# Values and state without padding, the state product on 64-row tiles and the state update on 64-column tiles, in a chunked recurrent block

**Profiler page.** How to read it: one execution, slowest core, us unless ns; L and a number is a source line. 1 busy time by engine, 2 the same in 40 slices (tenths; PEclk the granted TensorE clock), 3 DMA queues, 4 the chain that set the end, 5 groups by cost and what they waited for, 6 DMA issues and landing times.

```text
span 1865.3 us, 37270 instructions
## 1 busy us (share of the span) xinstructions
PE 1704.0 (91%) x12664; PEld 1529.8 (82%) x12664; DVE 1491.5 (80%) x3301; ACT 738.7 (40%) x1825; POOL 1060.6 (57%) x1382
## 2 busy tenths in 40 slices
PE   7899999899999999999999999989899999999996
PEld 4788888888888888888888888888788888888885
DVE  4687877888887787888888887788888788888784
ACT  3444334444434444434444434444434343434441
POOL 6256455666554656455566554666555556555654
PEclk9999999999999999999999999999999999999998
DMA  7000000000000000000000000000000000000000
GB/s 212 7 10 13 8 6 11 11 8 11 8 6 11 11 8 11 8 6 11 11 10 9 9 6 10 11 8 11 8 6 11 11 11 8 10 5 10 12 4 10
DMA packets 26377, 26.72 MB, mean 14 GB/s; under 512 B 4320, under 2 KB 22624, under 8 KB 26352
## 3 DMA queue, kind: packets, MB, share of 16 engines
q1 hardware_dynamic: 23888, 26.39, 4.5%
q10 hardware_dynamic: 2464, 0.01, 0.1%
HBM read 18.00 MB, written 8.39 MB: 14 GB/s over the span
## 4 chain that ended last, share of the span: by engine, by line
PE 43%; DVE 26%; issue 16%; POOL 10%; ACT 1%; POOLq 0%; DVEq 0%; ACTq 0%
PE ring L728 11%; PE ring L729 9%; PE ring L730 9%; DVE mix_k L1324 5%; PE ring L806 3%; DVE sk L1439 3%; PE ring L808 3%; PE ring L807 3%; POOL mh_sc L1233 3%; DVE dec L1465 3%; DVE mix_r L1324 3%; DVE v_sb L1472 2%; POOL sr L1208 2%; POOL dec L1202 2%; DVE hid L1488 1%
## 5 line engine op out<-in xcount | busy, mean ns | idle before, releaser
L1118 ACT ACTIVATE dec<-sc_ps,cols_aw 128x128 f32<-128x128 f32 x512 | 139.3, 383 | 397.8 <-PE sc_ps L817 397.8
L869 PE MATMUL num_ps<-v_sb,dec 128*128 128x130 f32 x1024 | 128.1, 278 | 52.1 <-DVE v_sb L1472 52.1
L1202 POOL TENSOR_SCALAR_AFFINE_SELECT dec<-dec 128x1024 f32<-128x1024 f32 x64 | 70.3, 1098 | 174.7 <-ACT dec L1118 166.2
L869 PEld LDWEIGHTS num_ps<-v_sb,dec 128*128 128x128 f32 x1024 | 119.2, 191 | 58.2 <-issue 54.2
L1225 POOL TENSOR_TENSOR mh_sc<-mh_st 128x8 f32<-128x8 f32 x64 | 13.6, 213 | 240.5 <-DVE mh_st L1517 240.5
L728 PE MATMUL ring<-xc_hi,wk_hi 128*128 128x256 f32 x512 | 145.9, 285 | 4.8 <-ACT q_t L1092 4.8
L1194 POOL TENSOR_TENSOR base<-base,xa 128x512 f32<-128x512 f32 x32 | 41.1, 1283 | 190.0 <-DVE xa L1404 190.0
L729 PE MATMUL ring<-xc_lo,wk_hi 128*128 128x256 f32 x512 | 142.9, 279 | 0.0
L730 PE MATMUL ring<-xc_hi,wq_lo 128*128 128x256 f32 x512 | 142.7, 279 | 0.0
L730 PE MATMUL ring<-xc_hi,wk_lo 128*128 128x256 f32 x512 | 142.7, 279 | 0.0
L729 PE MATMUL ring<-xc_lo,wq_hi 128*128 128x256 f32 x512 | 142.7, 279 | 0.0
(11 more groups left out here) (268 smaller groups left out, 6364.1 us busy)
## 6 DMA issues: line engine op xcount, KB each, us to landing
xin<-in_L_attn_x_dram SPq DMA_DIRECT2D x32, 256.0 KB, 2.7
out_dram<-base SPq DMA_DIRECT2D x64, 128.0 KB, 1.7
stage<-in_L_attn_W_q_dram SPq DMA_DIRECT2D x1, 1024.0 KB, 7.4
stage<-in_L_attn_W_k_dram SPq DMA_DIRECT2D x1, 1024.0 KB, 10.0
stage<-in_L_attn_W_v_dram SPq DMA_DIRECT2D x1, 1024.0 KB, 7.1
stage<-in_L_attn_W_o_dram SPq DMA_DIRECT2D x1, 1024.0 KB, 9.4
stage<-in_L_attn_W_skip_dram SPq DMA_DIRECT2D x1, 1024.0 KB, 11.5
ul<-in_L_attn_W_up_l_dram SPq DMA_DIRECT2D x1, 512.0 KB, 5.0
```

The lines of the kernel that those rows point to most:

```text
L869: mm = pe.matmul(num_ps[:, j // 2, j % 2 * PW:(j % 2 + 1) * PW], dec[:, i, j, :], v_sb[:, at:at + PW], start=False, stop=i == 1, skip_grou ...
L1118: ins = nc.scalar.activation(dec[:, j, i, :], sc_ps[:, j, i * T:(i + 1) * T], ACT.Exp, scale=-1.0, bias=cols_aw[:, c, hd:hd + 1])
L1202: nc.gpsimd.affine_select(out=d, in_=d, compare_op=ALU.is_ge, fill=0.0, base=0, pattern=[[0, H], [1, T]], channel_multiplier=-1).then_inc( ...
```

**Timings so far.**

| what | value |
|---|---|
| time, median of three | 1868.62 us (1868.21 to 1869.37) |
| span of the profiled execution | 1865.3 us |
| PE busy (matmuls) | 1704.0 us, 91% |
| PEld busy (weight loads) | 1529.8 us, 82% |
| DVE busy | 1491.5 us, 80% |
| POOL busy | 1060.6 us, 57% |
| ACT busy | 738.7 us, 40% |
| chain that ended last | PE 43%, DVE 26%, issue 16%, POOL 10% |
| scores on 64-row tiles, line 830, one tile of tokens | 16 instructions in 1.16 us |
| query times state, line 861, one tile of tokens | 8 instructions in 1.16 us |
| scaling the old state, line 1483 | 0.808 us at least, 1.745 us at most |

**Task.**

```python
def step(carry, inp):
    c, n, m = carry
    qt, kt, vt, it, ft = inp
    m_t = jnp.maximum(ft + m, it)
    ie = jnp.exp(it - m_t)
    fe = jnp.exp(ft - m_t + m)
    c = fe[:, :, None, None] * c + ie[:, :, None, None] * jnp.einsum('bhd,bhe->bhde', vt, kt)
    n = fe[:, :, None] * n + ie[:, :, None] * kt
    num = jnp.einsum('bhde,bhe->bhd', c, qt)
    den = jnp.maximum(jnp.sum(n * qt, -1, keepdims=True), 1.0)
    return ((c, n, m_t), num / den)
...
h = o * jnp.moveaxis(hs, 0, 1).reshape(Bs, Sl, HID)
hn = _layernorm(h.reshape(Bs, Sl, H, HD), mh_g, mh_b).reshape(Bs, Sl, HID)
out = (hn + x_skip) * jax.nn.silu(r_t)
return out @ W_down.T + b_down + x
```

**Patch.** The padding goes. `v_sb` is eight heads of 65 columns, `state` is 65 columns per pair with each head on its own 64 partitions, and the numerators lie by parity of the head, one PSUM bank for each. The query-state product becomes eight products of 64 rows and 65 columns instead of four of 128 rows and 130; the scores-values product stays at eight products with 128x128 weights, with 65 columns instead of 130; the state update becomes eight products with 64 weight columns (each head's own keys) and 65 columns instead of four with 128 and 130. VectorE adds the new state in one instruction of 128x260 instead of four of 64x130, from one PSUM bank; the second bank is not used by the update any more, so its turns are counted apart (`SC_TURNS`).

```diff
-    PW = 2 * (HD + 1)
+    HW = HD + 1
-        v_sb = sb("v_sb", [T, H * PW + HD + 1])
+        v_sb = sb("v_sb", [T, H * HW])
-        state = sb("state", [T, PAIRS, PW])
+        state = sb("state", [T, PAIRS, HW])
-        SC_USES = 3 * 4 - 1
+        SC_TURNS = (3, 2)
+        SC_USES = (3 * 4 - 1, 2 * 4)
...
                 for j in range(PAIRS):
-                    pe.matmul(num_ps[:, j // 2, j % 2 * PW:(j % 2 + 1) * PW], q_dec[:, j, :], state[:, j, :],
-                              start=j % 2 == 0, stop=False, skip_group_check=True)
+                    for i in range(2):
+                        p = slice(HD * i, HD * (i + 1))
+                        pe.matmul(num_ps[:, i, j * HW:(j + 1) * HW], q_dec[p, j, :], state[p, j, :],
+                                  start=j == 0, stop=False, skip_group_check=True)
                 emptied(kind, b, ("v", h, c))
                 for i in range(2):
-                    pe.wait_ge(sc_emptied[i], sc_free(b, h, c, 2))
+                    pe.wait_ge(sc_emptied[i], sc_free(b, h, c, 2, i))
                     for j in range(PAIRS):
                         hd = 2 * j + i
-                        at = (HD + 1) + PW * hd - (HD + 1) * i
-                        mm = pe.matmul(num_ps[:, j // 2, j % 2 * PW:(j % 2 + 1) * PW], dec[:, i, j, :],
-                                       v_sb[:, at:at + PW], start=False, stop=i == 1, skip_group_check=True)
+                        mm = pe.matmul(num_ps[:, i, j * HW:(j + 1) * HW], dec[:, i, j, :],
+                                       v_sb[:, hd * HW:(hd + 1) * HW], start=False, stop=True, skip_group_check=True)
                 mm.then_inc(num_filled, 1)
 
             def state_update(kind, b, h, c):
 
                 emptied(kind, b, ("kt", h, c))
-                for j in range(2):
+                for j in range(PAIRS):
                     for i in range(2):
-                        pr = 2 * j + i
-                        at = (HD + 1) + PW * 2 * pr
-                        rhs = v_sb[:, at:at + 2 * PW].rearrange("p (s w) -> p s w", s=2)[:, :, 0:HD + 1]
-                        mm = pe.matmul(sc_ps[:, j, i * PW:(i + 1) * PW], k_w[:, pr * T:(pr + 1) * T], rhs,
-                                       start=i == 0, stop=True, skip_group_check=True)
-                    mm.then_inc(sc_filled[j], 1)
+                        hd = 2 * j + i
+                        mm = pe.matmul(sc_ps[HD * i:HD * (i + 1), 0, j * HW:(j + 1) * HW],
+                                       k_w[:, hd * HD:(hd + 1) * HD], v_sb[:, hd * HW:(hd + 1) * HW],
+                                       start=j == 0, stop=True, skip_group_check=True)
+                mm.then_inc(sc_filled[0], 1)
...
-                num = num_ps[:, :, 0:4 * (HD + 1)].rearrange("p j (i w) -> p j i w", i=4)
+                num = num_ps[:, :, 0:PAIRS * HW].rearrange("p i (j w) -> p i j w", j=PAIRS)
...
-                    nc.vector.tensor_tensor(state[:], state[:], carry[:].unsqueeze(2).to_broadcast([T, PAIRS, PW]),
+                    nc.vector.tensor_tensor(state[:], state[:], carry[:].unsqueeze(2).to_broadcast([T, PAIRS, HW]),
                                             ALU.mult).then_inc(state_decayed, 1)
...
                 dve.wait_ge(state_decayed, b * 3 + (2 * h + c + 1))
-                for j in range(2):
-                    dve.wait_ge(sc_filled[j], sc_use(b, h, c, 3))
-                    chunk = sc_ps[:, j, 0:2 * PW].rearrange("p (i w) -> p i w", i=2)
-                    for s in range(2):
-                        p = slice(s * HD, (s + 1) * HD)
-                        w = slice(s * (HD + 1), (s + 1) * (HD + 1))
-                        own = state[p, 2 * j:2 * j + 2, w]
-                        ins = nc.vector.tensor_tensor(own, own, chunk[p, :, w], ALU.add)
-                    ins.then_inc(sc_emptied[j], 1)
+                dve.wait_ge(sc_filled[0], sc_use(b, h, c, 3, 0))
+                chunk = sc_ps[:, 0, 0:PAIRS * HW].rearrange("p (j w) -> p j w", j=PAIRS)
+                nc.vector.tensor_tensor(state[:], state[:], chunk, ALU.add).then_inc(sc_emptied[0], 1)
```

More of the change, by code:

```diff
@@ L648, in mlstm_rwkv_block @@
         out_stored = [sem(f"out_stored{c}") for c in range(2)]
-        buffers_cleared = sem("buffers_cleared")
         buffers_ready = sem("buffers_ready")
@@ L659, in mlstm_rwkv_block, with sc_use, sc_free @@
         pool_tile_step = sem("pool_tile_step")
-        SC_USES = 3 * 4 - 1
[L664 to L669, removed]
+        SC_TURNS = (3, 2)
+        SC_USES = (3 * 4 - 1, 2 * 4)
+        def sc_use(b, h, c, k, j):
+            return b * SC_USES[j] + (SC_TURNS[j] * (2 * h + c) + k)
+        def sc_free(b, h, c, k, j):
+            return b * SC_USES[j] + (SC_TURNS[j] * (2 * h + c) + k + 1)
         def tile_of(b, h, c):
@@ L814, in maxima @@
                 for j in range(2):
-                    pe.wait_ge(sc_emptied[j], sc_free(b, h, c, 0))
+                    pe.wait_ge(sc_emptied[j], sc_free(b, h, c, 0, j))
                     for i in range(4):
@@ L824, in scores @@
                 for j in range(2):
-                    pe.wait_ge(sc_emptied[j], sc_free(b, h, c, 1))
+                    pe.wait_ge(sc_emptied[j], sc_free(b, h, c, 1, j))
                 for i in range(PAIRS):
@@ L1114, in tile @@
                 for j in range(2):
-                    act.wait_ge(sc_filled[j], sc_use(b, h, c, 1))
+                    act.wait_ge(sc_filled[j], sc_use(b, h, c, 1, j))
                     for i in range(4):
@@ L1198, in mask @@
                 for j in range(2):
-                    pool.wait_ge(sc_emptied[j], sc_free(b, h, c, 1))
+                    pool.wait_ge(sc_emptied[j], sc_free(b, h, c, 1, j))
                 settle(pool, pool_settled)
@@ L1416, in reset_state @@
                 dve.wait_ge(state_cleared, b + 1)
-                nc.vector.memset(state[0:HD, :, HD:HD + 1], 1.0)
-                nc.vector.memset(state[HD:T, :, PW - 1:PW], 1.0).then_inc(state_reset, 1)
+                nc.vector.memset(state[:, :, HD:HW], 1.0).then_inc(state_reset, 1)
             def add_bias(kind, b, h, c, use):
@@ L1463, in weigh_scores @@
                 for j in range(2):
-                    dve.wait_ge(sc_filled[j], sc_use(b, h, c, 2))
+                    dve.wait_ge(sc_filled[j], sc_use(b, h, c, 2, j))
                     nc.vector.tensor_tensor(dec[:, j], sc_ps[:, j, :].rearrange("p (i t) -> p i t", i=PAIRS),
@@ L1470, in v_copy @@
                 bank, emptied = filled(kind, b, ("v", h, c))
-                dst = v_sb[:, HD + 1:].rearrange("p (h w) -> p h w", h=H)[:, :, 0:HD]
+                dst = v_sb[:].rearrange("p (h w) -> p h w", h=H)[:, :, 0:HD]
                 nc.vector.tensor_tensor(dst, bank.rearrange("p (h d) -> p h d", h=H),
@@ L1487, in divide_and_gate @@
                 dve.wait_ge(den_ready, 2 * t + 2)
-                nc.vector.tensor_tensor(hid[c][:].rearrange("p (j i) d -> p j i d", j=2), num[:, :, :, 0:HD],
+                nc.vector.tensor_tensor(hid[c][:].rearrange("p (j i) d -> p i j d", i=2), num[:, :, :, 0:HD],
                                         den[:].unsqueeze(3).to_broadcast([T, 2, 4, HD]),
@@ L1605, in _ @@
             nc.vector.memset(row_m[0][:, 0:1], 0.0)
[L1606 to L1609, removed]
+            nc.vector.memset(v_sb[:].rearrange("p (h w) -> p h w", h=H)[:, :, HD:HW], 1.0).then_inc(buffers_ready, 1)
             x_low("first", 0, 0, 0, 0)
```

**Predicted.** VectorE and GpSimd were taken to set the pace from the first tile's numerators to the second's weighed scores, TensorE close behind, later the projections. Gains of 26 and 10 us sum to 36, giving 1832 us, between 1812 and 1852.

**Outcome.** Run time went up by 0.65%.

The changed kernel takes 1878.98 us (median of five, 1876.51 to 1887.80) against 1868.62 us: ratio 1.0065, 95% interval 1.0045 to 1.0084. It is slower by 0.65%, a small difference but clear of the noise, where a gain to 1832 us was forecast.

The account below looks back on a forecast made before the run.

Parts of the forecast that it names:

- The scores-values products do not gain, since their weight load holds the distance: TensorE, scores-values: 128 weight columns take about 0.11 us, the whole start distance, so halving the moving columns does not shorten it.
- The query-state product on 64-row tiles takes as long as before, the update on 64-column tiles up to 0.4 us less: TensorE: query-state's 16 instructions take 1.16 us, as its 8 now; overlapping state-update tiles may save up to 0.4 us, uncounted.
- the rival that the forecast priced: TensorE's 64-row and 64-column tiles do not overlap, 0.11 us an instruction: about 1883 us; slower given chance 0.05.
- One addition of 0.42 us instead of four in 1.20 us: VectorE, adding the new state: four additions of 1.20 us become one of about 0.42 us.
- Scaling falls to 0.42 us, and by half where GpSimd works beside it, which was to give first halves 0.65 us more: VectorE's state scaling: 0.82 to about 0.42 us; halving up to 1.745 us gives 0.65 us in 16 first halves, 10 us.
- 0.8 us in each half, as VectorE's wait for the second mask goes (0.53 us) and TensorE then holds the skip addition: VectorE's 0.53 us mask wait goes, skip addition starts 0.3 us earlier until TensorE holds it: 26 us over 32 halves.
- Nothing counted from TensorE or its clock: TensorE: little expected; the possible saving of up to 0.4 us from overlapping update tiles was left out of the sum.
- The sum, 36 us: Whole kernel: 26 us from 32 halves plus 10 us from 16 first halves, giving 1832 us.

**Why the prediction was wrong.**

**The main cause.** The change adds 117 instructions to TensorE's loop body of 1,645, counted in the trace from one return of the loop to the next. Nearly all come from eight products instead of four for the state and for the update, each f32 product being two weight loads and two matmuls. With them the loop ran over one more border of the 256-instruction blocks in which code is fetched, no longer stayed loaded, and was fetched again on every pass: the instruction queue moved 141 packets instead of 14, nine a pass. With the loop's instructions untouched and only moved 200 further on in TensorE's program, by 50 tiny products ahead of it, the changed kernel took 1825.56 us with 16 packets, a ratio of 0.9785 to the kernel before; the kernel before moved by the same 200 stayed at 1.0005. The other way round, the old loop, moved by 150 semaphore increments ahead of it, fetched 141 packets, stalled at the end of every pass, and took 1928.08 us, some 48 us more after the cost of the increments. So the change itself is worth about 40 us (1865.56 less 1825.56), the forecast was 36, and the refetch took about 50: it turned those 40 us into a loss of 10 (1878.98 less 1868.62).

The places of the loop in five of these kernels, in TensorE's records, with borders about at 708, 964, 2500 and 2756:

| kernel | loop from, to | blocks touched | instruction packets | us a pass |
|---|---|---|---|---|
| before | 778, 2423 | 7 | 14 | 111.86 |
| before, moved by 150 | 928, 2573 | 8 | 141 | 114.92 |
| before, moved by 200 | 977, 2622 | 7 | 15 | 111.91 |
| changed | 778, 2539 | 8 | 141 | 113.03 |
| changed, moved by 200 | 977, 2738 | 7 | 16 | 109.34 |

Moved by 230 increments in place of the 200, the changed loop ran from 1008 to 2769, 13 records over the border, and fetched again (142 packets, 113.83 us a pass); the old loop at that place did not (15 packets). That seven blocks stay and eight do not is read from these seven kernels alone; the places of the borders are estimated from where the fetches lie among the records.

The Trainium skill, page "Runtime: NRT & Kernel Launch", section "Instruction fetch mechanics", says that TensorE's instruction memory holds 2048 instructions, is refilled in blocks of 256, and that a taken branch to a target outside the current window of two such blocks forces a fetch and a stall. The traces agree with the blocks (16 KB a packet, fetches some 256 records apart) and with the stall (2.28 us in the pass shown). They do not agree with the window: the loop of the kernel before, which touches seven blocks, returned to its start 14 times without a fetch. Nor does the page's figure say that a loop of 1,762 instructions, under 2048, can be refetched for its place alone; the runs show that.

**What the refetch costs.** TensorE's time from first product to first product, means over the sequences, in us ("moved by 200" is the kernel of 1825.56 us):

| stretch | before | changed | changed, moved by 200 |
|---|---|---|---|
| first half: tile 0 to tile 1 | 13.03 | 13.86 | 12.85 |
| tile 1 to the feed-forward products | 20.62 | 19.54 | 19.58 |
| these to the second half | 23.16 | 23.09 | 22.86 |
| second half: tile 0 to tile 1 | 13.02 | 12.85 | 12.84 |
| tile 1 to the feed-forward products | 19.11 | 18.39 | 18.42 |
| these to the next pass | 23.00 | 25.25 | 22.81 |

The changed kernel loses 2.44 us at the end of the pass, the gap until the loop's first block is there again, and 1.01 us in the first tile behind it. The second is a mean over unequal sequences: behind 7 of the 14 gaps the clock had dropped (0.62 of full speed in four us around the end of one gap, with products of 0.63 instead of 0.39 us) and the tile took 14.3 to 15.8 us, behind the other seven 12.9 to 13.0. Why the clock fell behind some gaps only stays open. All else equals the moved kernel within 0.23 us.

**Point by point.**

- *The scores-values products do not gain, since their weight load holds the distance*: right in that they do not gain. They start 0.115 us apart with 65 columns, as with 130 (0.11), and their weight loads stayed at 192 ns; no run changed the load alone.
- *The query-state product on 64-row tiles takes as long as before, the update on 64-column tiles up to 0.4 us less*: right, 1.01 us against 1.16, and 0.69 against 1.06. The sixteen instructions start about 0.05 and 0.03 us apart, so the tiles overlap, and the rival that the forecast priced, tiles that do not overlap and cost 0.11 us an instruction, did not occur; that it gave 1883 us, near the measured time, is chance.
- *One addition of 0.42 us instead of four in 1.20 us*: right, 0.42.
- *Scaling falls to 0.42 us, and by half where GpSimd works beside it, which was to give first halves 0.65 us more*: mis-sized. It takes 0.66 us and at most 1.47 against 0.82 and 1.745; halving the columns took off a fifth and a sixth, not half. From the second tile to the feed-forward products first halves gained 0.35 us more than second ones (1.04 against 0.69).
- *0.8 us in each half, as VectorE's wait for the second mask goes (0.53 us) and TensorE then holds the skip addition*: right in the mechanism. VectorE waits 0.77 us for TensorE there and none for the mask. From the second tile to the feed-forward products a second half gained 0.69 us and a first half 1.04. With VectorE's state work put back to its old size that stretch rose from 19.54 to 20.79 us in first halves and from 18.39 to 19.52 in second ones, so this gain is VectorE's.
- *Nothing counted from TensorE or its clock*: 0.18 us a half were gained ahead of the second tile, and in second halves they stayed with VectorE's old work put back, so they are TensorE's shorter products. Another 0.2 to 0.3 us a half came behind the feed-forward products: from the first group of these to the second TensorE takes 4.4 us or more where the clock falls to half and 3.0 to 3.2 where it does not, and it fell there in 20 of 30 halves before and in 8 of 30 in the moved kernel; part of that is lost again later in the half. Why it fell less often there stays open.
- *The sum, 36 us*: near the worth of the work (40 us), in part by luck, and wrong as the time. Summed over the halves, the stretch that the forecast counted on gave about 28 us and not 36; about 6 from TensorE's products and some 8 behind the feed-forward products, both put at nothing, made up for it (the two profiled executions differ by 41). The failed step is what the sum left out: it counted 16 instructions for 8 on TensorE as a matter of their pace alone, and not as code that the loop must hold. What the runs showed in its place is the refetch of the loop on every pass, 113.03 us a pass instead of 109.34, about 50 us in all. The page before already had the sign of it: 14 instruction packets for 15 passes means that a loop was staying loaded, and nothing in the forecast asked how much longer it could get.

**What to carry to other kernels.**

When a change adds instructions to a loop, count them on each engine and read the line of the instruction queue before and after: packets that grow with the number of passes, and idle time put down to issue ahead of the loop's first instruction, meant here that the loop was being fetched anew. Then the place of the loop counts as well as its length, and a few hundred cheap instructions ahead of it, where the engine waits anyway, can be worth more than the change. A change that moves the time the wrong way may still be good work: compare the time of a pass by stretches before throwing it away.

**What the runs showed of the hardware that was not expected.**

- A loop of 1,762 TensorE instructions ran its passes after the first without a single fetch at one place and with nine packets a pass at another 200 records away; the difference was about 50 us.
- The stall can bring a second cost behind it: in the pass shown the granted clock was 0.62 around the end of 2.28 us of idle TensorE. It fell so behind 7 of 14 gaps, which makes 1.01 us a pass on the mean beside the 2.44 us of the gap.
- 230 semaphore increments in a row on TensorE, about 0.15 us each, held the first product until 36.4 us, where it otherwise starts at 5.9; 50 products of one row and one column (200 instructions) in the same place moved the time by nothing that can be measured.
- Weight loads of 64 columns took 138 ns (median) against 192 for 128, and on alternating 64-column tiles 16 of them with their matmuls of 65 moving columns took 0.69 us, where 8 with 128 columns and matmuls of 130 took 1.06.
